# Attention scores of two layers as 64x64 tiles, two steps into two banks

**Profile.** The page is one execution under the profiler, slowest core; times in us unless marked ns, Lnnn a source line. Parts: engine busy times, 40 slices in busy tenths (PEclk is TensorE's granted clock), DMA queues, the critical chain, the costliest instruction groups (busy, mean ns, idle before and its releaser), DMA issues.

```text
span 2698.2 us, 44296 instructions
## 1 busy us (share of the span) xinstructions
PE 2402.1 (89%) x15363; PEld 1656.6 (61%) x15363; DVE 1345.8 (50%) x2579; ACT 1191.0 (44%) x2428; POOL 837.5 (31%) x659
## 2 busy tenths in 40 slices
PE   4698998989989899998999989898998999989878
PEld 3466665665667566675666657666675666657645
DVE  1564454546545464454645545464454645545443
ACT  2244544435444444444444444444444444444343
POOL 4242241323313332142422423233132422423222
PEclk8899999999999999999999999999999999999999
DMA  6000000000000000000000000000000000000000
GB/s 172 13 5 5 17 5 17 1 5 17 5 17 1 13 9 5 17 5 13 5 5 17 5 17 1 13 9 5 17 5 13 5 5 17 5 17 1 5 1 5
DMA packets 82349, 34.75 MB, mean 13 GB/s; under 512 B 61668, under 2 KB 81416, under 8 KB 82184
## 3 DMA queue, kind: packets, MB, share of 16 engines
q1 hardware_dynamic: 80564, 30.85, 4.5%
q10 hardware_dynamic: 1620, 1.27, 0.2%
HBM read 27.91 MB, written 4.19 MB: 12 GB/s over the span
## 4 chain that ended last, share of the span: by engine, by line
PE 48%; issue 27%; DVE 17%; ACT 4%; POOL 4%; DVEq 0%; POOLq 0%; ACTq 0%
PE bank L1001 18%; PE bank L1339 5%; DVE mx L1601 4%; PE bank L1260 3%; PE bank L1054 3%; DVE scan L1540 3%; PE bank L1222 3%; DVE probs L1605 3%; PE bank L1149 2%; PE bank L1372 2%; PE bank L1104 2%; DVE scan L1533 2%; PE bank L1282 2%; POOL b_tok L631 1%; DVE sx L1480 1%
## 5 line engine op out<-in xcount | busy, mean ns | idle before, releaser
L671 POOL TENSOR_TENSOR arena<-arena,head 128x512 f32<-128x512 f32 (+1 forms) x224 | 351.9, 1597 | 666.3 <-ACT arena L746 372.2
L867 ACT ACTIVATE probs<-probs 128x512 f32<-128x512 f32 x320 | 201.4, 629 | 358.4 <-DVE probs L1605 358.4
L1601 DVE TENSOR_REDUCE mx<-bank 128x8 f32<-128x512 f32 (+1 forms) x320 | 219.3, 685 | 135.3 <-PE bank L1222 81.5
L1149 PEld LDWEIGHTS bank<-ident,probs 128*128 128x128 f32 x1280 | 144.4, 141 | 196.2 <-issue 103.1
L746 ACT ACTIVATE probsT<-bank 128x512 f32<-128x512 f32 x320 | 189.0, 591 | 166.7 <-PE bank L1149 165.5
L1605 DVE TENSOR_TENSOR probs<-bank,mx 128x512 f32<-128x512 f32 x320 | 221.2, 691 | 19.1
L1592 DVE TENSOR_TENSOR b_tok<-bank,b_tok 128x512 f32<-128x512 f32 x64 | 44.2, 691 | 372.6 <-PE bank L1339 278.1
L1149 PE MATMUL bank<-ident,probs 128*128 128x128 f32 x1280 | 203.5, 282 | 24.0 <-DVE o_tok L1620 23.9
L646 POOL TENSOR_TENSOR scan<-scan,rT 128x512 f32<-128x512 f32 x128 | 188.9, 1495 | 111.3 <-DVE scan L1540 111.3
L1260 PE MATMUL bank<-arena,qT 128*64 128x512 f32 x768 | 207.1, 618 | 0.0
L1540 DVE TENSOR_TENSOR_SCAN scan<-decay,scan 128x520 f32<-128x520 f32 x128 | 183.7, 1474 | 0.0
(11 more groups left out here) (224 smaller groups left out, 4542.1 us busy)
## 6 DMA issues: line engine op xcount, KB each, us to landing
Kaug<-in_mask_Bx1xSxS_ff SPq DMA_DIRECT2D x64, 128.0 KB, 2.7
x_tok<-in_x SPq DMA_DIRECT2D x16, 256.0 KB, 2.7
ctx_tok<-in_ctx SPq DMA_DIRECT2D x16, 256.0 KB, 2.7
out<-b_tok SPq DMA_DIRECT2D x16, 256.0 KB, 2.2
m_w<-in_L_xattn_mlp_w SPq DMA_DIRECT2D x2, 1024.0 KB
fc_w<-in_L_xattn_fc_w SPq DMA_DIRECT2D x1, 1024.0 KB
proj_w<-in_L_xattn_proj_w SPq DMA_DIRECT2D x1, 1024.0 KB
crow<-in_ctx SPq DMA_DIRECT2D x32, 4.0 KB
```

The lines of the kernel that those rows point to most:

```text
L671: pool.tensor_tensor(dst, src[:, None, :].to_broadcast([P, CH, n_keys]), head16[:, :, None].to_broadcast([P, CH, n_keys]), ALU.mult)\
L867: act.activation(slot, slot, ACT.Exp).then_inc(sig[f"exp{layer}"], 1)
L1149: ins = pe.transpose(bank("T", layer, n)[:, m * P:(m + 1) * P], probs[n % 3][:, m * P:(m + 1) * P], ident[:])
L1601: dve.tensor_reduce(top, scores, AX, ALU.max).then_inc(sig["vector_step_x"], own_x.one())
```

**Old kernel.**

- median of 3 runs: 2709.0 us (2706.57 to 2709.03)
- the profiled execution's own time / its span: 2700.05 us / 2698.2 us
- PE busy / PEld busy: 2402.1 us (89%) / 1656.6 us (61%)
- DVE / ACT / POOL busy: 1345.8 us (50%) / 1191.0 us (44%) / 837.5 us (31%)
- mean granted TensorE clock: 0.978
- chain that ended last: PE 48%, issue 27%, DVE 17%, ACT 4%, POOL 4%
- score matmuls of layers 2 and 3 (L1260): 768 records, 207.1 us busy
- key blocks on GpSimd (L671): 224 instructions, 351.9 us busy

**Task.**

```python
# layer 2: 64 queries, 64 keys per sequence
q = (x @ q_w + q_b).reshape(B, LQ, H, HD).transpose(0, 2, 1, 3)
k = (ctx @ k_w + k_b).reshape(B, LK, H, HD).transpose(0, 2, 1, 3)
scores = jnp.where(mask, jnp.einsum('bhqd,bhkd->bhqk', q, k) * scale, mask_value)
attn = jax.nn.softmax(scores, axis=-1)
out = jnp.einsum('bhqk,bhkd->bhqd', attn, v)
# layer 3: 64 queries, 128 keys per sequence (context and latents)
attn = jnp.einsum('bkhd,bnhd->bhkn', q, kmat) / DH
attn = jax.nn.softmax(jnp.where(full_mask[:, None, None, :], attn, -jnp.inf), axis=-1)
attn_out = jnp.einsum('bhkn,bnhd->bkhd', attn, v)
```

**Modification.** The key block of a chunk keeps its 128 partitions, but heads h and h+4 now share a column range: rows 0 to 63 hold four heads and rows 64 to 127 the other four, so a block is half as wide. A score matmul takes 64 rows by 64 columns (one sequence, one row half). Two steps, n and n+1, are issued together: the lower row half goes to the bank of step n, the upper to that of n+1, each after a mask matmul of its own row half. In layer 3 the scores go through four banks (0, 1, 5, 6) and one chunk serves a pair of steps; in layer 2 they stay in two banks and both chunks lie side by side in each step. All four key blocks of layer 2 are built before the layer. The bank of the second norm's transpose moves to 7, the mask rows stand twice (partitions 0 and 64), and the values of layer 2 follow the new order of heads.

```diff
-SRING, TRING, OBANK = [0, 1], [2, 3], 4
+SRING, TRING, OBANK = {1: [0, 1], 2: [0, 1], 3: [0, 1, 5, 6]}, [2, 3], 4
...
+FIXED = {"y_bonus": VRING[0], "x_half1": 0, "x_half2": 0, "x_half3": 0, "y_turn2": ATTBANK}
...
+    if for_tensor and layer != 1:
+        if s % 2 == 1:
+            events = [event for event in events if event[0] != "S"]
+        elif layer == 2:
+            events.sort(key=lambda event: "T S PV O BACK".split().index(event[0]))
...
+        def block_keys(layer, p, c, of_pair):
+            if layer == 2:
+                block = kblk[p][:, c * BANK:(c + 1) * BANK]
+            else:
+                block = kblk[c][:, :]
+            return block.rearrange("p (b h n) -> p b h n", b=2, h=CH // 2)[:, of_pair[0]:of_pair[-1] + 1]
...
+            step(pool.tensor_tensor(head4[:], head16[:, 0:CH // 2], head16[:, CH // 2:CH], ALU.add))
...
             def key_block(layer, n, n_keys, of_pair=range(2)):
                 p, c = n // C, n % C
-                for b2 in of_pair:
-                    src = keys(c, n_keys)[:, (2 * p + b2) * n_keys:(2 * p + b2 + 1) * n_keys]
-                    dst = kblk[n % 2][:, b2, 0:CH * n_keys].rearrange("p (h n) -> p h n", h=CH)
-                    pool.tensor_tensor(dst, src[:, None, :].to_broadcast([P, CH, n_keys]),
-                                       head16[:, :, None].to_broadcast([P, CH, n_keys]), ALU.mult)\
-                        .then_inc(sig[f"kblk{layer}"], 1)
+                first, n_seqs = 2 * p + of_pair[0], len(of_pair)
+                src = keys(c, n_keys)[:, first * n_keys:(first + n_seqs) * n_keys].rearrange("p (b n) -> p b n", b=n_seqs)
+                shape = [P, n_seqs, CH // 2, n_keys]
+                pool.tensor_tensor(block_keys(layer, p, c, of_pair), src[:, :, None, :].to_broadcast(shape),
+                                   head4[:, None, :, None].to_broadcast(shape), ALU.mult)\
+                    .then_inc(sig[f"kblk{layer}"], 1)
...
             def x_kv2(j):
                 pool.wait_ge(*taken(j, "k2"))
-                for n in range(2):
+                for n in range(NP * C):
                     key_block(2, n, L)
-
-            def x_att2(j, part):
-                for kind, n in attention_part(2, part):
-                    if kind == "S" and n + 2 < NP * C:
-                        pool.wait_ge(*full(j, "S", 2, n))
-                        key_block(2, n + 2, L)
...
+            def pair_scores(layer, n_keys, mask):
+                def score(j, n):
+                    p = n // 2 if layer == 2 else n // 2 // C
+                    chunks = list(range(C)) if layer == 2 else [n // 2 % C]
+                    if layer == 3 and n // 2 < 2:
+                        pe.wait_ge(sig["kblk3_dve"], nth(j, "kblk3_dve", n // 2 + 1))
+                    pe.wait_ge(sig[f"kblk{layer}"], nth(j, f"kblk{layer}", C * p + chunks[-1] + 1))
+                    for r in range(2):
+                        pe.wait_ge(*spare(j, "S", layer, n + r))
+                    rows_of = [slice(r * L, (r + 1) * L) for r in range(2)]
+                    for r in range(2):
+                        two = slice(r * L, r * L + 2)
+                        pe.matmul(bank("S", layer, n + r)[:], half_rows[two],
+                                  mask[two, p, None, :].to_broadcast([2, BANK // n_keys, n_keys]), start=True, stop=False)
+                    width = BANK // len(chunks)
+                    for k, c in enumerate(chunks):
+                        for b2 in range(2):
+                            at = (2 * p + b2) * L
+                            for r in range(2):
+                                block = block_keys(layer, p, c, [b2])[rows_of[r], 0].rearrange("p h n -> p (h n)")
+                                ins = pe.matmul(bank("S", layer, n + r)[b2 * L:(b2 + 1) * L, k * width:(k + 1) * width],
+                                                qT[rows_of[r], c, at:at + L], block, start=False,
+                                                stop=c == chunks[-1])
+                                if b2 == 1 and c == chunks[-1]:
+                                    ins.then_inc(fills("S", layer, n + r), 1)
                 return score
...
-                    dve.tensor_tensor(kblk[n][:, 1, 0:CH * LK3].rearrange("p (h n) -> p h n", h=CH),
-                                      src[:, None, :].to_broadcast([P, CH, LK3]),
-                                      head16[:, :, None].to_broadcast([P, CH, LK3]), ALU.mult)\
+                    shape = [P, CH // 2, LK3]
+                    dve.tensor_tensor(block_keys(3, 0, n, [1])[:, 0], src[:, None, :].to_broadcast(shape),
+                                      head4[:, :, None].to_broadcast(shape), ALU.mult)\
                         .then_inc(sig["kblk3_dve"], 1)
```

More of the change, by code:

```diff
@@ L66 @@
 NORMS = {"x": 4, "y": 2}
-CONSTS_BUILT = 63
-FIXED = {"y_bonus": VRING[0], "x_half1": SRING[0], "x_half2": SRING[0], "x_half3": SRING[0]}
+CONSTS_BUILT = 65
+FIXED = {"y_bonus": VRING[0], "x_half1": 0, "x_half2": 0, "x_half3": 0, "y_turn2": ATTBANK}
 def steps_of(layer, first, last):
@@ L90, with attention_part @@
 ]
-def attention_part(layer, s, for_scalar=False):
+def attention_part(layer, s, for_scalar=False, for_tensor=False):
     n, per, events = STEPS[layer], PER_O[layer], []
@@ L113, in psum_plan @@
     place, uses, turn = {}, [0] * 8, {"x": 0, "y": 0}
+    own, stream = {"x": [0] * 8, "y": [0] * 8}, ["x"]
     def take(*name, bank=None, ring=None):
@@ L120, in take @@
         assert name not in place
-        place[name] = (bank, uses[bank])
+        place[name] = (bank, uses[bank], stream[0], own[stream[0]][bank])
         uses[bank] += 1
+        own[stream[0]][bank] += 1
     def attention(layer, part):
         per = PER_O[layer]
-        for kind, n in attention_part(layer, part):
+        ring = SRING[layer]
+        for kind, n in attention_part(layer, part, for_tensor=True):
             if kind == "S":
-                take("S", layer, n, bank=SRING[n % len(SRING)])
+                for k in range(n, n + (1 if layer == 1 else 2)):
+                    take("S", layer, k, bank=ring[k % len(ring)])
             elif kind == "T":
@@ L151, in psum_plan @@
         kind, part = (segment.split() + ["0"])[:2]
+        stream[0] = kind[0]
         if kind.startswith("x_att"):
@@ L164, in psum_plan @@
                 take(*name, ring=kind[0], bank=FIXED.get(kind))
-    return place, uses
-PLACE, USES = psum_plan()
+    return place, uses, own["y"]
+PLACE, USES, Y_USES = psum_plan()
 BEFORE = [2] + [1] * 7
@@ L177 @@
     "x2": 1, "kk_squared": 1, "resid": 5, "mask_rows": 1,
-    "kblk1": NB, "kblk2": NP * C * 2, "kblk3": 2 * NP * C - 2, "kblk3_dve": 2,
+    "kblk1": NB, "kblk2": NP * C, "kblk3": NP * C, "kblk3_dve": 2,
     "exp1": STEPS[1], "exp2": STEPS[2], "exp3": STEPS[3],
@@ L204, in build @@
         head16 = sb("head16", [P, CH])
-        half_rows = sb("half_rows", [2, P], BF16)
+        head4 = sb("head4", [P, CH // 2])
+        half_rows = sb("half_rows", [L + 2, P], BF16)
         turned = ["Wr", "Wk", "Wv", "Wg", "Wo", "ffn_Wk", "ffn_Wr", "ffn_Wv"]
@@ L302, in build @@
         mask3_raw = sb("mask3_raw", [2, NP, L], I32)
-        mask2 = sb("mask2", [2, NP, L], BF16)
-        mask3 = sb("mask3", [2, NP, LK3], BF16)
+        mask2 = sb("mask2", [L + 2, NP, L], BF16)
+        mask3 = sb("mask3", [L + 2, NP, LK3], BF16)
         mx = sb("mx", [P, 2, 8])
@@ L313, in build @@
         o_tok = [sb(f"o_tok{k}", [P, E]) for k in range(2)]
-        sizes = {"keyT": C * NB * LK3, "oT": C * T, "kblk": 2 * 2 * CH * LK3}
+        sizes = {"keyT": C * NB * LK3, "oT": C * T, "kblk": 2 * 2 * BANK}
         arena = sb("arena", [P, max(sum(sizes.values()), MI * T, 8 * C * E)])
@@ L321, in build @@
         at += sizes["oT"]
-        kblk = [arena[:, at + k * 2 * CH * LK3:at + (k + 1) * 2 * CH * LK3].rearrange("p (b n) -> p b n", b=2)
-                for k in range(2)]
+        kblk = [arena[:, at + k * 2 * BANK:at + (k + 1) * 2 * BANK] for k in range(2)]
         hT = arena[:, 0:MI * T].rearrange("p (m t) -> p m t", m=MI)
@@ L343, in bank, with use_of @@
             return psum[PLACE[name][0]]
+        def use_of(i, *name):
+            b, k, stream, own = PLACE[name]
+            if stream == "y":
+                return b, own if isinstance(i, int) and i == 0 else (i - 1) * USES[b] + Y_USES[b] + k
+            if isinstance(i, int) and i == NT - 1:
+                return b, i * USES[b] + Y_USES[b] + own
+            return b, i * USES[b] + Y_USES[b] + k
         def spare(i, *name):
-            b, k = PLACE[name]
-            return drained[b], i * USES[b] + k + BEFORE[b]
+            b, use = use_of(i, *name)
+            return drained[b], use + BEFORE[b]
         def full(i, *name):
-            b, k = PLACE[name]
-            return filled[b], i * USES[b] + k + 1 + BEFORE[b]
+            b, use = use_of(i, *name)
+            return filled[b], use + 1 + BEFORE[b]
         def taken(i, *name):
-            b, k = PLACE[name]
```

(38 more changed lines are left out.)

**Estimate beforehand.** TensorE was taken to bound layer 3, with VectorE becoming the limit, and VectorE's scans and ScalarE layer 2. Roughly 0.8 us plus 1.0 us, summed as 1.8 to 2.0 us per batch over 16, took 2709 to 2678 us, range 2645 to 2704.

**Outcome.** The edit cost 2.6% of the run time.

The changed kernel takes 2778.9 us (median of 4 runs, 2769.41 to 2783.23) against 2707.78 us for the kernel before, run beside it: a ratio of 1.0264, 95% interval 1.0228 to 1.0301. It is slower, where 2678 us were forecast.

The account below looks back on a forecast made before the run.

Parts of the forecast that it names:

- the small tiles run together: Attention scores on TensorE: four 64x64 tiles run together, two steps' scores taking about one step's time, 0.5 us less per step.
- layer 3 gains 1.8 to 2.0 us per batch: Layer 3 attention: roughly 0.8 us through VectorE plus 1.0 us on the token shift, 16 times, about 31 us.
- 0.8 us that VectorE lets through: Layer 3's 5 settled steps: TensorE saves about 2.5 to 3 us; VectorE, becoming the limit, lets through roughly 0.8 us.
- The shift's term: Token shift's subtraction, 1.72 us beside a GpSimd key block, no longer slowed, at 0.69 us: 1.0 us gained.
- the release of TensorE costs nothing: Layer 3: of TensorE's 2.5 to 3 us saving roughly 0.8 us counts; no price is put on the rest.
- layer 2 counts nothing: Layer 2: scans and ScalarE bound, matmuls are off the path, GpSimd's products merely move to another VectorE collision; nothing counted.
- The strongest way to a slower kernel: Score matmuls' two row groups do not overlap: about 1 us more per stage start, 32 stages, near 2735 us; slower overall 0.10.

**Why the prediction was wrong.**

The forecast was 2678 us, by a sum of 1.8 to 2.0 us per batch gained in layer 3 and nothing counted in layer 2; the time is 2778.9 us. The main cause is TensorE's clock: with its scores shortened, TensorE waits for VectorE and ScalarE, and the clock falls to 1.2 GHz for 24.4 us of each batch, against 3.9 us before. The second cause is a collision of GpSimd and VectorE in layer 2, which makes a stretch there 1.2 us longer in each batch and TensorE wait 1.83 us.

**That the small tiles run together** held. Two steps' scores take 1.09 us; with the same order but matmuls of 128 rows they take 1.94 us. The Trainium skill says the same, "TensorE: Matmul & The Clock Gate", section "Part 3: Packing small matmuls — row/col tiling": matmuls in different row and column groups run concurrently. The trace agrees, with 1.09 against 1.94 us.

**That layer 3 gains 1.8 to 2.0 us per batch** came out in size, at full clock, but not by the terms of the sum, so that part of it was luck. The sum had 0.8 us that VectorE lets through and 1.0 us for the subtraction of the token shift, no longer slowed by GpSimd. With TensorE's waits filled by matmuls that nobody reads, the stretch from layer 3's first mask to its last subtraction is 17.53 us, only 0.93 less than the 18.46 of before. The shift's term was right: its subtraction takes 0.69 instead of 1.72 us, and it starts 0.42 us earlier. Against this, GpSimd's bias additions, which now come about 4 us earlier in the layer, run beside one of VectorE's mixing products behind the shift, which takes 1.13 instead of 0.48 us: a collision that the forecast did not see. Another 1.08 us came where it counted nothing, in the tail from the last subtraction to the layer's output sum: 7.70 us in the batches of the changed kernel that ran it at 2.4 GHz, against 8.78. The tail is 7.71 us as well with the small score matmuls issued twice and with score matmuls of 128 rows, so it became shorter by the order of two steps in a pair and not by the small tiles.

**That the release of TensorE costs nothing** is the step that failed. The prediction saw that VectorE would become the limit: of some 2.5 to 3 us that TensorE saves per batch it let 0.8 us through and let the rest go as idle time without a price. It had a price. In layer 3 TensorE now waits for exponentials, up to 2.4 us at once; in one batch it is busy 1.06 and 1.36 of 3 us in two of three successive stretches, and behind the second the clock falls to 0.50 and stays there into the work behind the attention, where TensorE is the bound: the tail takes 10.22 us instead of 7.70. The test is direct: with those waits filled, the kernel takes 2722.1 instead of 2778.9 us though TensorE has more to do, and no time at 1.2 GHz is left between layer 2's first mask and its last subtraction, in layer 3 or in its tail. That the small tiles as such were to blame is ruled out: with the same small score matmuls issued twice, the mean clock is 0.976. The Trainium skill reports the like of another kernel, "TensorE: Matmul & The Clock Gate", section "A second HAM failure mode: psum-queue depth-cycling": there TensorE idles briefly between groups of matmuls so frequently that its clock goes back and forth between the two levels. The trace agrees, with 58 stretches at 0.50 against 22 in the kernel before.

**That layer 2 counts nothing**, since GpSimd's products merely move to another collision, is the second failure, one of size. Freed of its key blocks, GpSimd starts the product with the scan beside VectorE's bonus product, which then takes 2.65 instead of 0.85 us; the stretch to layer 2's last subtraction goes from 12.91 to 14.09 us, and it is 14.10 us in the batches at full clock too. This collision stands at a worse place than the one it replaced, in which GpSimd's product ran beside VectorE's scans (3.06 us for two of them, 2.36 us now): VectorE holds a bank there that TensorE waits for, 1.83 us in each batch, so it also brings the clock down. With one more wait, which holds GpSimd back until the bonus product is done, the kernel takes 2725.5 us, and the stretch 12.30 us. "SBUF — State Buffer" of the Trainium skill, section "Who interferes with whom", has the mechanism: a VectorE instruction with two inputs in SBUF and a GpSimd instruction that reads SBUF exclude each other, and the one that issues second waits. The trace agrees: the bonus product reads two tensors in SBUF, comes second and lasts 2.65 us.

**The strongest way to a slower kernel** that it named, row groups that do not overlap, did not happen; the loss came by a way that it did not name. (Its price, 1 us at each of 32 stages on 2709 us, would come to 2741 us, not 2735.)

The account per batch, from the stretches that ran at 2.4 GHz: layer 3 and its tail 2.0 us less, layer 2 1.2 us more, the rest within 0.2 us; that would have been about 0.6 us, or some 10 us over 16 batches, faster. This is an estimate: layer 3's stretch never ran wholly at 2.4 GHz in the changed kernel and is taken from the one with the waits filled (17.53 us), and two of layer 2's figures rest on one or two batches. By it the clock took 8.0 us per batch (168.29 less the 160.33 that the stretches at 2.4 GHz add up to) against 1.7 before (162.64 less 160.92, added up in the same way): 6.2 us more, or 100 us over 16 batches. The net, 5.65 us per batch or 90 us, is a little above the 83 us by which the two profiled runs differ. With GpSimd held back and layer 3's waits filled, the changed kernel takes 2681.0 us, ratio 0.9898 (0.9864 to 0.9931) to before.

One part stays open. 2.5 of the 5.7 us lost per batch lie in layer 1 and what runs beside it, which the change does not touch. There the same work takes 51.9 us in the batches where the clock stays up (12 of 14 before, 4 of 14 after) and more in the others. With the waits of layers 2 and 3 filled, this stretch still loses (54.9 us). With GpSimd held back it loses little (53.0 us), so that 1.7 of the 4.2 us per batch which that edit takes off lie here. But the collision does not decide it: with layer 2 as before, where there is no such collision, the stretch takes 54.4 us, and with the scores issued twice, where the collision is there, 53.1 us. What decides which batches lose there was not tried.

**What to carry to other kernels.**

A saving on an engine that is not the limit is not free on TensorE: where a shorter matmul only makes TensorE wait for another engine, look at the granted clock of the stretch and of the TensorE-bound work right behind it, and price the work there at half speed. Before moving work of GpSimd earlier, see which VectorE instruction with two SBUF inputs it will run beside, and who waits for that. When TensorE's busy time rises though its work fell, read the clock row first.

**What the runs showed of the hardware that was not expected.**

Useless matmuls made the changed kernel 57 us faster (2722.1 instead of 2778.9 us): 11 per batch, 0.54 us each, 95 us of TensorE's busy time in all, put where TensorE waited.

The same work and the same wait were not always followed by the same clock. Layer 1 of the changed kernel in two consecutive batches, at the same place of the batch, stretches of 2 us:

```profile
1646.74:1648.74 2.00, 1.33 (x5) 0.95 (x6) 0.59 (x2) 1.80 (x5) 0.00 (x0) 1.00 0.00 0
1648.74:1650.74 2.00, 2.00 (x16) 1.08 (x16) 1.70 (x4) 0.60 (x1) 1.18 (x1) 1.00 0.00 0
```

```profile
1811.25:1813.25 2.00, 1.50 (x5) 0.96 (x6) 0.60 (x2) 1.63 (x5) 0.00 (x0) 1.00 0.00 0
1813.25:1815.25 2.00, 2.00 (x10) 1.00 (x12) 1.36 (x4) 0.10 (x1) 1.17 (x1) 0.55 0.00 0
```

The same instructions with the same wait of 1.00 us (TensorE busy 1.33 and 1.50 of 2 us) were followed by full clock in one batch and by half clock in the next. What made the difference is not shown. In this kernel the stretch of layer 1 is 52.0 us in the four batches that keep the clock and 54.75 us in the mean, which is a reason to read differences of this size by stretches and not by the total.
